# A vision-transformer layer on one core: new load order, new token tiles, mask written on chip

**Trace summary.** One profiled execution on the slowest core, in us unless ns is written; L12 is line 12 of the kernel. 1 busy time (PEld: TensorE's weight loads), 2 busy tenths in 40 slices (PEclk: granted clock), 3 DMA queues, 4 the chain that ended last, 5 costly groups with the idle time before them and its releaser, 6 DMA issues.

```text
span 57.1 us, 1019 instructions
## 1 busy us (share of the span) xinstructions
PE 47.3 (83%) x308; PEld 38.1 (67%) x308; DVE 35.0 (61%) x149; ACT 30.1 (53%) x78; POOL 22.5 (39%) x36
## 2 busy tenths in 40 slices
PE   2999909899659999999999999999776878589700
PEld 1768708699449999997999998864323447267500
DVE  1000082420005399799945796999999999999720
ACT  5300002212499502346566659938949989899200
POOL 4700000340001996994840040053765959950000
PEclk9999999999999999999999999999999999999999
DMA  0689989999999100000000000000000000000262
GB/s 0 174 224 279 230 241 283 272 225 224 379 375 332 64 0 0 11 0 0 0 6 0 0 0 0 0 11 0 0 0 6 0 0 0 0 0 0 67 187 71
DMA packets 3714, 5.23 MB, mean 92 GB/s; under 512 B 1099, under 2 KB 2877, under 8 KB 3613
## 3 DMA queue, kind: packets, MB, share of 16 engines
q1 hardware_dynamic: 3709, 5.17, 32.2%
HBM read 4.71 MB, written 0.45 MB: 90 GB/s over the span
## 4 chain that ended last, share of the span: by engine, by line
PE 38%; DMA 17%; DVE 17%; SPq 9%; POOL 5%; issue 5%; ACT 1%; DVEq 1%
DMA patch_sb<-patches_dram 17%; PE psum L739 11%; PE psum L783 6%; PE psum L806 5%; DVE y_sb L605 4%; PE psum L859 4%; PE psum L793 3%; POOL yg_sb L337 2%; SPq L273 2%; POOL rinv L329 2%; DVE alpha L543 2%; SPq L272 2%; PE psum L772 2%; PE psum L824 2%; DVE st L522 2%
## 5 line engine op out<-in xcount | busy, mean ns | idle before, releaser
L739 PE MATMUL psum<-wtok_sb,patch_sb 128*128 128x192 f32 (+1 forms) x60 | 13.0, 357 | 2.6 <-DMA wtok_sb<-w_tok_dram 1.4
L739 PEld LDWEIGHTS psum<-wtok_sb,patch_sb 128*128 128x128 f32 (+1 forms) x60 | 10.4, 200 | 3.9 <-DMA patch_sb<-patches_dram 3.0
L885 PE MATMUL psum<-warm_sb 128*128 128x256 bf16 x39 | 6.9, 337 | 1.0 <-DVE warm_sb L700 1.0
L370 ACT ACTIVATE h_sb<-psum 128x192 f32<-128x192 f32 (+1 forms) x5 | 1.6, 324 | 10.3 <-PE psum L754 10.3
L315 POOL TENSOR_TENSOR rstd<-ve,expo 128x1 f32<-128x1 f32 (+1 forms) x5 | 3.6, 728 | 8.4 <-DVE ve L490 8.3
L329 POOL TENSOR_TENSOR rinv<-ve,expo 128x1 f32<-128x1 f32 (+1 forms) x5 | 3.2, 651 | 9.4 <-DVE ve L533 9.4
L885 PEld LDWEIGHTS psum<-warm_sb 128*128 128x128 bf16 x39 | 4.6, 119 | 2.6 <-DVE warm_sb L700 1.0
L337 POOL TENSOR_TENSOR yg_sb<-y_sb,gout_sb 128x512 f32<-128x512 f32 x4 | 5.1, 1276 | 2.2 <-DVE y_sb L605 2.2
L480 DVE BATCH_NORM_STATS2 st<-h_sb 128x6 f32<-128x192 f32 (+1 forms) x5 | 1.7, 348 | 6.7 <-ACT h_sb L370 6.7
L783 PE MATMUL psum<-xT_sb,a_sb 96*96 96x128 f32 (+1 forms) x40 | 4.8, 268 | 0.0
L783 PEld LDWEIGHTS psum<-xT_sb,a_sb 96*96 96x96 f32 x40 | 4.5, 163 | 0.1
(11 more groups left out here) (99 smaller groups left out, 108.8 us busy)
## 6 DMA issues: line engine op xcount, KB each, us to landing
patch_sb<-patches_dram SPq DMA_DIRECT2D x3, 384.0 KB, 9.9
win_f<-w_in_dram SPq DMA_DIRECT2D x1, 768.0 KB, 9.8
wtok_sb<-w_tok_dram SPq DMA_DIRECT2D x3, 192.0 KB, 3.6
patch_sb<-patches_dram SPq DMA_DIRECT2D x3, 128.0 KB, 2.7
wout_f<-w_out_dram SPq DMA_DIRECT2D x1, 384.0 KB, 10.1
out_dram<-out_sb SPq DMA_DIRECT2D x2, 192.0 KB, 2.3
wqk_sb<-w_qk_dram SPq DMA_DIRECT2D x1, 288.0 KB, 5.6
gout_sb<-g_out_dram SPq DMA_DIRECT2D x1, 256.0 KB, 8.0
```

Source lines behind the costliest of these rows:

```text
L739: nc.tensor.matmul(in_embed[t][0:n, 0:D], patch_sb[:, t, k, 0:n], wtok_sb[:, k, :], start=(k == 0), stop=False)
L885: nc.tensor.matmul(in_warm[:, 0:2 * P], warm_sb[:, 0:P], warm_sb[:], start=True, stop=True)
```

**Old kernel.**

| what | us |
| --- | --- |
| time, median of 3 runs | 58.82 (58.43 to 59.21) |
| span of the profiled execution | 57.1 |
| TensorE matmul busy in the span | 47.3 |
| VectorE busy | 35.0 |
| ScalarE busy | 30.1 |
| GpSimd busy | 22.5 |
| HBM read | 4.71 MB |

**Computes.**

```python
h = patches(x) @ W.T + b                      # (16, 36, 768) -> (16, 36, 192)
h = concat([cls_tok, h], axis=1)              # (16, 37, 192)
u = layernorm(h)
q, k, v = split(u @ W_proj.T, 3)
h = h + u + softmax(q @ k.T + causal) @ v     # within each image
u = layernorm(h)
def bitlinear(x, w, g):
    x = x * rsqrt(mean(x * x) + 1e-6) * g
    s = 127 / max(abs(x));  xq = clip(round(x * s), -128, 127) / s
    m = 1 / mean(abs(w));   wq = clip(round(w * m), -1, 1) / m
    return xq @ wq.T
up, gate = split(bitlinear(u, w_in, g_in), 2)           # 192 -> 2 x 512
h = h + bitlinear(silu(gate) * up, w_out, g_out)        # 512 -> 192
```

**Patch.** Tiles become 128, 114, 128, 111 and 111 rows, so the fourth and fifth begin with an image and look back nowhere; the second and third look back 17 and 20 tokens exactly. Patches of tiles 1 to 4 go into one buffer in which every partition holds six rows of 464 tokens; they are still loaded in the old pieces of 128 and 80 tokens. Loads are split between SyncE's and ScalarE's queues, the token rows are loaded as three pairs of rows into a zeroed tile, and GpSimd writes the mask. One store per tile replaces the stores of pairs. The one-column operations of VectorE take another form with the same arithmetic, and the last tile's rounding (`yr`) moves from VectorE to ScalarE. Orders, fillers and PSUM banks change on all engines. `SIZE[t]` becomes `ROWS[t]`, and `P * t` becomes `FIRST[t]`, throughout. The diff, cut:

```diff
-EMBED_PARTS = 3
+EMBED_PARTS = 2
+ROWS = [128, 114, 128, 111, 111]
+FIRST = [sum(ROWS[:t]) for t in range(TILES)]
+REACH = [FIRST[t] % CTX for t in range(TILES)]
+SPAN = [REACH[t] + ROWS[t] for t in range(TILES)]
+MASK_OF = [0, 1, 2, 0, 0]
+MASKS = 3
+MASK_IMAGES = 4
...
-        in_embed = [psum[b] for b in (0, 0, 3, 0, 3)]
+        in_embed = [psum[b] for b in (0, 1, 4, 1, 2)]
...
-        patch_sb = sb("patch_sb", [P, TILES, KCH, P])
+        patch0_sb = sb("patch0_sb", [P, KCH, P])
+        patch_sb = sb("patch_sb", [P, KCH, TOKENS - P])
...
         @block.sync
             for p in range(EMBED_PARTS):
                 part = slice(PART_CH * p, PART_CH * (p + 1))
-                sp.dma_start(patch_sb[:, 0, part], patches[:, 0, part]).then_inc(s_patch0[p], 16)
-                sp.dma_start(wtok_sb[:, part], w_tok[:, part]).then_inc(s_wtok[p], 16)
-                if p == EMBED_PARTS - 2:
-                    sp.dma_start(token_sb[:], token_rows).then_inc(s_token, 16)
-            sp.dma_start(wqk_sb[:], w_qk).then_inc(s_wqk, 16)
-            sp.dma_start(patch_sb[:, 1], patches[:, 1]).then_inc(s_patch[1], 16)
-            sp.dma_start(wv_sb[:], w_v).then_inc(s_wv, 16)
+                sp.dma_start(patch0_sb[:, part], patches[:, 0, part]).then_inc(s_patch0[p], 16)
+            part = slice(PART_CH, KCH)
+            sp.dma_start(wtok_sb[:, part], w_tok[:, part]).then_inc(s_wtok[1], 16)
+            sp.dma_start(patch_sb[:, :, P * 1 - P:P * 1 - P + SIZE[1]],
+                         patches[:, 1, :, 0:SIZE[1]]).then_inc(s_patch[1], 16)
...
             sp.dma_start(win_f[:], w_in).then_inc(s_win, 16)
-            sp.dma_start(mask_sb[:], mask).then_inc(s_mask, 16)
-            sp.dma_start(patch_sb[:, 2], patches[:, 2]).then_inc(s_patch[2], 16)
-            sp.dma_start(wout_f[:], w_out).then_inc(s_wout, 16)
-            for t in range(3, TILES):
-                sp.dma_start(patch_sb[:, t, :, 0:SIZE[t]], patches[:, t, :, 0:SIZE[t]]).then_inc(s_patch[t], 16)
...
+            store(0); store(1); store(3)
...
         @block.gpsimd
+            nc.gpsimd.memset(mask_sb[:], 0.0).then_inc(mask_zeroed, 1)
+            pool.wait_ge(mask_zeroed, 1)
+            for w in range(MASKS):
+                shown = mask_sb[:, w].rearrange("p i c -> p (i c)")
+                nc.gpsimd.affine_select(out=shown, in_=shown, compare_op=ALU.is_ge, fill=-3e38, base=REACH[w],
+                                        pattern=[[-1, MASK_IMAGES * CTX]], channel_multiplier=1).then_inc(mask_causal, 1)
+            for w in range(MASKS):
+                pool.wait_ge(mask_causal, w + 1)
+                nc.gpsimd.affine_select(out=mask_sb[:, w], in_=mask_sb[:, w], compare_op=ALU.is_ge, fill=-3e38,
+                                        base=CTX - 1 - REACH[w], pattern=[[CTX, MASK_IMAGES], [0, CTX]],
+                                        channel_multiplier=-1).then_inc(mask_ready, 1)
...
         @block.scalar
+            nc.scalar.dma_start(wtok_sb[:, 0:PART_CH], w_tok[:, 0:PART_CH]).then_inc(s_wtok[0], 16)
+            act.wait_ge(token_zeroed, 1)
+            for r in range(0, KIND_ROWS, 32):
+                nc.scalar.dma_start(token_sb[r:r + 2], token_rows[r:r + 2]).then_inc(s_token, 16)
+            nc.scalar.dma_start(wqk_sb[:], w_qk).then_inc(s_wqk, 16)
+            nc.scalar.dma_start(wv_sb[:], w_v).then_inc(s_wv, 16)
+            nc.scalar.dma_start(wout_f[:], w_out).then_inc(s_wout, 16)
+            nc.scalar.dma_start(gin_sb[:], g_in.partition_broadcast(P)).then_inc(s_gin, 16)
+            nc.scalar.dma_start(gout_sb[:], g_out.partition_broadcast(P)).then_inc(s_gout, 16)
...
-            hc(0); acopy(0); xTc(0); wabs_(0); vc(0); hc(1); gTc(0); wabs_(1); prb(0); hc(2); hc(3); xTc(1)
+            hc(0); hc(1); acopy(0); xTc(0); vc(0); gTc(0); xTc(1); wabs_(0); wabs_(1); gTc(1); prb(0); hc(2)
...
+            store(2); store(4)
...
         @block.vector
+            nc.vector.memset(token_sb[:], 0.0).then_inc(token_zeroed, 1)
...
-                nc.vector.tensor_tensor(smax1[0:n, t:t + 1], xmax[0:n, t:t + 1], rinv2[0:n, t:t + 1],
+                nc.vector.tensor_scalar(smax1[0:n, t:t + 1], xmax[0:n, t:t + 1], rinv2[0:n, t:t + 1], None,
                                         ALU.mult).then_inc(smax1_ready, 1)
...
         @block.tensor
             def PT(t):
-                if BACK[t]:
-                    nc.tensor.transpose(in_pT[t][:, 0:n], prob[0:n, t, 0:P], ident[0:n, 0:n])
+                if REACH[t]:
+                    m = ROWS[t - 1]
+                    nc.tensor.transpose(in_pT[t][0:m, 0:n], prob[0:n, t, P - m:P], ident[0:n, 0:n])
...
             def PV(t):
-                if BACK[t]:
-                    nc.tensor.matmul(in_pv[t][0:n, 0:D], pT_sb[:, t, 0, 0:n], v_sb[:, t - 1, :], start=True, stop=False)
+                if REACH[t]:
+                    m = ROWS[t - 1]
+                    nc.tensor.matmul(in_pv[t][0:n, 0:D], pT_sb[0:m, t, 0, 0:n], v_sb[0:m, t - 1, :],
+                                     start=True, stop=False)
...
-            Ea(0); Eb(0); Ec(0); A(0)
-            pe.wait_ge(h_ready, 1)
-            Ea(1); Eb(1)
-            pe.wait_ge(a_ready, 1)
-            T1(0); Ec(1); GT(0); V(0); Ea(2); wsm(0); Eb(2)
-            pe.wait_ge(wscale_ready, 1)
-            S(0); Ec(2)
...
+            Ea(0); busy(5); Eb(0); Ea(1); Eb(1); A(0); T1(0); Ea(2); V(0); GT(0); T1(1); Eb(2); Ea(3); GT(1); S(0)
+            pe.wait_ge(v_ready, 1)
+            wsm(0); Eb(3); wsm(1); PT(0)
             pe.wait_ge(wscale_ready, 1)
+            S(1); Ea(4); Eb(4); PV(0); PT(1); T1(2); V(1); T1(3)
...
-            F1u(4); busy(10)
-            pe.wait_ge(silu_ready, 5)
-            T3(0); busy(8); F2(0)
-            pe.wait_ge(y_ready, 5)
-            T3(1); T3(2); T3(3); F2(1); T3(4)
+            F1u(3); F1g(4); F1u(4); T3(0); busy(13); F2(0); T3(1); T3(2); F2(1); T3(3); T3(4); F2(2); F2(3)
             pe.wait_ge(out_ready, 1)
-            F2(2); F2(3); F2(4)
+            F2(4)
```

More of the change, by code:

```diff
@@ L79, in build @@
         psum = [bank(f"psum{b}") for b in range(8)]
-        in_embed = [psum[b] for b in (0, 0, 3, 0, 3)]
[L81 to L93, removed]
+        in_embed = [psum[b] for b in (0, 1, 4, 1, 2)]
+        in_a = [psum[b] for b in (2,)]
+        in_xT = [psum[b] for b in (3, 0, 1, 5, 4)]
+        in_gT = [psum[b] for b in (6, 2, 6, 2, 2)]
+        in_v = [psum[b] for b in (5, 0, 0, 0, 1)]
+        in_score = [psum[b] for b in (3, 5, 3, 5, 4)]
+        in_pT = [psum[b] for b in (0, 4, 6, 1, 0)]
+        in_pv = [psum[b] for b in (3, 1, 3, 2, 6)]
+        in_q1T = [psum[b] for b in (6, 5, 2, 4, 6)]
+        in_gate = [psum[b] for b in (3, 3, 1, 2, 1)]
+        in_up = [psum[b] for b in (4, 0, 5, 3, 4)]
+        in_q2T = [psum[b] for b in (0, 6, 2, 1, 4)]
+        in_out = [psum[b] for b in (5, 3, 0, 6, 5)]
+        in_wsum = [psum[b] for b in (5, 6)]
         in_warm = psum[7]
-        patch_sb = sb("patch_sb", [P, TILES, KCH, P])
+        patch0_sb = sb("patch0_sb", [P, KCH, P])
+        patch_sb = sb("patch_sb", [P, KCH, TOKENS - P])
         wtok_sb = sb("wtok_sb", [P, KCH, D])
@@ L107, in build @@
         identb = sb("identb", [P, P], BF16)
-        mask_sb = sb("mask_sb", [P, WIN_AT[-1]], BF16)
+        mask_sb = sb("mask_sb", [P, MASKS, MASK_IMAGES, CTX], BF16)
+        mask_rows = mask_sb[:].rearrange("p w i c -> p w (i c)")
         wqk_sb = sb("wqk_sb", [HALF, 4, D])
@@ L174, in build @@
         s_token = sem("s_token")
+        token_zeroed = sem("token_zeroed")
         s_gin = sem("s_gin")
@@ L181, in build @@
         s_wv = sem("s_wv")
-        s_mask = sem("s_mask")
+        mask_zeroed = sem("mask_zeroed")
+        mask_causal = sem("mask_causal")
+        mask_ready = sem("mask_ready")
         ident_zeroed = sem("ident_zeroed")
@@ L287, in _ @@
[L287 to L294, removed]
@@ L295, in _ @@
-            sp.wait_ge(s_stored, 16 * 3)
+                sp.dma_start(patch0_sb[:, part], patches[:, 0, part]).then_inc(s_patch0[p], 16)
[3 more added lines that the diff above has]
+                         patches[:, 1, :, 0:SIZE[1]]).then_inc(s_patch[1], 16)
+            sp.dma_start(patch_sb[:, :, P * 2 - P:P * 2 - P + SIZE[2]],
+                         patches[:, 2, :, 0:SIZE[2]]).then_inc(s_patch[2], 16)
@@ new lines, in _, with store @@
+            sp.dma_start(patch_sb[:, :, P * 3 - P:P * 3 - P + SIZE[3]],
+                         patches[:, 3, :, 0:SIZE[3]]).then_inc(s_patch[3], 16)
+            sp.dma_start(patch_sb[:, :, P * 4 - P:P * 4 - P + SIZE[4]],
+                         patches[:, 4, :, 0:SIZE[4]]).then_inc(s_patch[4], 16)
+            sp.dma_start(win_f[:], w_in).then_inc(s_win, 16)
+            def store(t):
+                sp.wait_ge(out_ready, t + 1)
+                sp.dma_start(out[FIRST[t]:FIRST[t] + ROWS[t], :], out_sb[0:ROWS[t], t, :]).then_inc(s_stored, 16)
@@ L298, in _ @@
+            store(0); store(1); store(3)
+            sp.wait_ge(s_stored, 16 * TILES)
```

(98 more changed lines are left out.)

196 lines of the change are left out of this document (54 added, 142 removed).

**Estimate beforehand.** Loads bound the kernel until 16.3 us, TensorE to 35.2 us, then VectorE. Attention ending 2.7 us sooner, 2.5 us of it kept by VectorE, with the ending unchanged, gave 56.3 us, range 54.4 to 58.3 us.

**Effect.** New time over old: 1.021, so slower.

| | before | after |
| --- | --- | --- |
| time, median of 4 runs, us | 58.78 (58.43 to 59.21) | 60.20 (59.71 to 60.57) |
| ratio, 95% interval | | 1.021 (1.013 to 1.030) |
| span of the profiled execution, us | 57.1 | 57.5 |
| TensorE, VectorE busy, us | 47.3, 35.0 | 45.5, 34.3 |
| ScalarE, GpSimd busy, us | 30.1, 22.5 | 30.3, 24.4 |

The kernel became 2.1% slower. The ratios here compare undisturbed executions only, while a median is over all of a kernel's runs, so the two can differ.

The account below looks back on a forecast made before the run.

Parts of the forecast that it names:

- the last residual addition and the store: End of the kernel: both keep their form, about 3 us after the last matmul.
- the gain: VectorE, following in order, keeps 2.5 us of the 2.7 us by which attention ends sooner.
- The mechanism: Patches load ahead of w_in, so 42 of 60 embedding records precede TensorE's first wait for w_in's sum, against about 28.
- The sum over w_in: On ScalarE, ahead of the first softmax: put at about 17.5 us, begun at 15.11 us before.
- the first transposed probabilities: Early attention: they come only about 1 us earlier, 21.5 us instead of 22.76 us.
- the end of attention: TensorE's dense stretch, full until 35.2 us before: to end near 32.5 us, 2.7 us sooner.
- The rival: Loads and softmax: w_in 3 us later, slower patches, ScalarE holding back every softmax, 60.5 us; slower by over 2% 0.11.
- rows of 512 bytes: Patch loads, part of the way to 60.5 us: such rows slow the patches; no size of its own.

**Why the prediction was wrong.**

**The main cause: the stores.** The prediction (56.3 us, faster) took the last residual addition and the store to keep their form, so it put nothing in its sum for the new row counts of the stores. Measured was 60.20 us, against 58.78 us before. The store did not keep its form: tiles of 111 and 114 rows are stored by 3 and 6 DMA engines, where the stores before used 16, with the completion packets (3 and 6 against 16) read as one for each engine. From the last addition to the end of the span the kernel took 2.6 us before and 4.1 us after, while the addition itself came 1.2 us earlier. With the 111 and 114 rows stored as 96 + 15 and 112 + 2 that end fell to 2.4 us and the ratio to the old kernel from 1.021 to 0.991 (0.980 to 1.003), an interval that holds 1. The old kernel with its last 80 rows stored as 37 + 43, with one completion packet for each piece, went to 62.51 us, its end from 2.6 to 5.5 us. Row counts that let a tile begin with an image, 111 = 3 x 37 and 114, had only 3 and 6 completion packets. Of the 3.9 us between the forecast and the measured time the stores are 1.5 us and the gain that did not come is 1.3 us: without the stores' loss the kernel would have been about as fast as before, and with the whole gain besides it would have come near the forecast.

**The gain was mis-sized, 1.2 us instead of 2.5 us.** The mechanism was there: embedding work behind 16.3 us fell from 7.19 to 5.32 us, and VectorE's work left at 35.2 us fell by 1.75 us. Two terms were off. The sum over w_in was put at 17.5 us and began at 19.02 us, so the first transposed probabilities came at 22.64 us, not 21.5 us. The load of w_in was not slower but later:

```profile
L279 SPq DMA_DIRECT2D win_f<-w_in_dram x1: 549/549/549, 5.3 to 5.3; - x1
...
L276 SPq DMA_DIRECT2D win_f<-w_in_dram x1: 4085/4085/4085, 8.0 to 8.0; - x1
```

Before (L279) its issue began at 5.3 us and took 0.55 us, and its rows moved from 8.9 to 14.1 us; after (L276) its issue began at 8.0 us and took 4.1 us, and its rows moved from 13.1 to 18.4 us. And 35.2 us was taken for the end of attention, to come 2.7 us sooner, where the last tile's value matmul ended at 38.1 us before and 39.2 us after, 1.1 us later. That VectorE nevertheless finished 1.2 us earlier comes of the 1.75 us that it had left less to do at 35.2 us (0.7 us of it because its work fell from 35.0 to 34.3 us in all, the rest done sooner), minus idle time behind 35.2 us, which grew from 54.53 - 35.2 - 18.59 = 0.7 us to 53.36 - 35.2 - 16.84 = 1.3 us.

**The rival's number came near by luck.** The prediction's way to a slower kernel, 60.5 us, named w_in landing 3 us late and holding up every softmax, and rows of 512 bytes slowing the patches. The sum over w_in did start 3.9 us later, but the last addition came 1.2 us sooner, not later; with w_in loaded ahead of the last two tiles' patches the sum started 2.06 us sooner and the last addition 0.3 us sooner, though that made patches late in its place. The patches were not late: the last tile's were all there by 15.6 us, 18.6 us before. No run shows their rows of 512 bytes slowing them. The time that was lost lies in the stores, which the rival did not name.

**What the account leaves open.** In the profiled executions: 1.2 us less computation, 1.5 us (4.1 - 2.6) more at the end. Outside the span, device time minus span was 1.75 to 1.84 us in the executions of the old kernel and 2.17 to 2.24 us in those of the changed one, 0.4 us more; one load on the second queue does not bring it (1.80 and 1.83 us), and what does was not found. That makes 0.7 us of the 1.4 us. Most of the rest is that the profiled execution of the changed kernel was the shortest of four, 57.5 us against 57.9 to 58.4 us. The longer executions go with a lower clock of TensorE: over both groups of runs of the changed kernel, five with a mean granted clock of 0.933 to 0.949 had spans of 57.9 to 58.8 us, three with 0.973 to 0.993 had 57.1 to 57.7 us. That the clock is the cause is not shown. With the stores cut, one execution whose granted clock was 0.50 for 6.8 us took 55.8 us, as did one with a mean of 1.00, and fillers where TensorE stood still did not draw the executions together (57.95 to 61.30 us).

**What to carry to other kernels.**

A tile's row count is also the row count of its store. Here stores of 80, 96, 112, 128 and 256 rows had 16 completion packets, those of 114 and 111 had 6 and 3, and those of 37 and 43 had one. So prefer multiples of 16, and where another count is wanted, cut the store into pieces (111 rows as 96 + 15 had 16 and 15 completion packets here, 114 as 112 + 2 had 16 and 2). Look at the time between the last arithmetic instruction and the end of the span as a stage of its own; no compute engine was busy for more than 0.03 us in the windows behind the last addition above, so no busy share shows it. When loads are reordered, count what waits behind each of them in every engine's instruction list: here making one load earlier moved the wait to another.

**What the runs showed of the hardware that was not expected.**

When the old kernel stored its last 80 rows as 37 and 43 rows on one queue, the two stores ran one behind the other, their completion packets 1.75 us apart, although no other store was moving data after 56.4 us. The changed kernel shows the same of two stores on two queues. The fourth tile's store, on SyncE's queue, has its three completion packets at 55.23, 55.50 and 55.57 us; the fifth tile's, on ScalarE's, moved its first row at 55.24 us, had 1.1 row packets under way at once up to 55.50 us and 3.0 from 55.6 to 56.7 us. So a store ran on engines that the store ahead of it had just left, as far as the packet records, which name no engine, can show it. With most of the later tiles' patches in rows of 512 bytes (2304 packets), and two queues, the loads moved more at first than with rows of 3 KB and one queue, and less at the end. Below are GB/s in 40 slices of the span, 1.4 us each, before and then after: 256 to 355 against 224 to 283 in the third to tenth slice, then 215, 154 and 46 against 379, 375 and 332. Over the whole of the loading neither was faster: 4.71 MB were there by 19.5 us before, 4.40 MB by 18.4 us after. Which of the differences did what was not tested.

```profile
GB/s 0 174 224 279 230 241 283 272 225 224 379 375 332 64 0 0 11 0 0 0 6 0 0 0 0 0 11 0 0 0 6 0 0 0 0 0 0 67 187 71
```

```profile
GB/s 0 119 355 345 324 256 326 306 317 310 215 154 46 0 0 0 0 0 0 0 0 0 6 0 0 6 0 11 0 0 0 0 0 0 0 68 67 100 59 28
```
